# Summing a weight's rows: GpSimd over the loaded chunks and matmuls with ones, in place of a second reading

## The chip, the cores and the metric

One NeuronCore of a Trainium2 chip runs one launch of the kernel. The metric is the device time of a launch in microseconds. Engines are named as in the profile: PE is TensorE's matmul, PEld its weight load, DVE VectorE, ACT ScalarE, POOL GpSimd, SP SyncE (whose queue, SPq, issues the DMAs).

## The reference, cut to what matters

```python
def cond(x, embedding, W0, b0, W1, b1, W2, b2, weight, bias_k):
    h = gelu(embedding @ W0 + b0); h = gelu(h @ W1 + b1)
    att = softmax(h @ W2 + b2)                       # 64 x 8
    agg_w = einsum('bk,koi->boi', att, weight[..., 0])
    agg_b = att @ bias_k
    return einsum('boi,bih->boh', agg_w, x) + agg_b[:, :, None]

def ffn(x, weight, bias, lora_A, lora_B, starts):
    y = einsum('bsd,od->bso', x, weight) + bias      # weight 1024 x 1024
    seg = searchsorted(starts, arange(B), side='right') - 1
    a = clip(seg - 1, 0, 2)
    lo = einsum('bsr,bor->bso', einsum('bsd,brd->bsr', x, lora_A[a]), lora_B[a])
    return y + where(seg > 0, lo, 0)

out = x + ffn(cond(x, ...), ...)                     # x: 64 x 64 x 1024 f32
```

## The kernel before

The work is turned round: the kernel first multiplies `x` by the weight and `lora_A` (together 1072 columns, `COLS`), and then mixes the channels of the product by `agg_w`. `agg_b` is a constant along the hidden axis, so what it contributes through the weight is `agg_b` times the sum of each weight row (and of each row of `lora_A`). These sums are what the change is about.

Every f32 product is made of three matmuls over a high part and a low part (`hi`, `lo`): ScalarE copies a value into the high part, VectorE subtracts it from the value to get the low part. The weight lies in four blocks `(j, half)`, each of four chunks (`HK`) of 128 rows by 536 columns (`HC`), and comes in eight DMAs (`w_raw<-in_wa`, 536 KB, two chunks each). 32 tiles of 128 rows form 16 pairs. The first two pairs are multiplied plainly (`plain(q, n)`, eight steps of 24 matmuls each, line L1166), while the weight is still being split; from pair 2 on a loop runs a scheme with seven products in place of eight (`product`, L1193). For it VectorE makes four sums of weight blocks in place (`w_sum`, L837) and splits them (`t_op_low`, L841).

The order on each engine is written out by hand, and semaphores tie the engines together. In the first 40 us VectorE makes the low parts of the first tiles (`x_first_low`, L824), of the weight's pieces (`w_low`, L831), the four `w_sum`, and, for each result of `plain`, `z_low` (L905) and `p_chain` (L909 to L915). TensorE waits for these: step 0 of a pair for `w_low`, the later steps for `z_low` of the result that they overwrite, and `plain(1, 0)` for `z_low(0, "12")` and its `p_chain`.

The sums are made by a second reading: SyncE loads `lora_A` and the weight row by row (`load_wn`, nine loads into four places of `wn_sb`), ScalarE sums each along the free axis (`sum_wn`, L683 and L685), nine in all, strewn through its order. From `a_sum` VectorE and TensorE make the sums for the adapters (`a_rep`, `abc_ps`, `sum_cases`); a matmul turns `ws_col` (L1275); ScalarE and VectorE split it (`ws_hi`, `ws_lo`, L1044), SyncE writes the three parts to `ws_scratch` and, when they have landed, fills rows of `b_sel` from it (`fill_sums`, L427). The last matmul of each output half (`mix_z`, L1228) reads `b_sel`. SyncE's fills of the other rows of `b_sel` and its loads of `xo` wait for the sums too (`wn_summed`), since `wn_sb` lies in the same memory. GpSimd writes zeros, ones and small constants, and then nothing.

Of the kernel before, what the change touches and what calls it, by code (L numbers as in the profile page):

```python
# [17 lines left out]
LR = NLORA * RANK  # L18
# [67 lines left out]

WN = HID // P
WN_PLACES = 4


def adaln_ffn(nc, x, x_t, cond_pack, b2, mixw, bias_k, wa, up_b, b_rows, w_rows, a_rows, starts, consts, out):
# [14 lines left out]
    with ctx:  # L106
        def sb(name, shape, dt=F32):
            return ctx.enter_context(nc.sbuf_tensor(name, shape, dt))
# [6 lines left out]
        def at(name, shape, place, dt=F32):  # L115
            return nc.alloc_sbuf_tensor_at(name, shape, dt, offset=place)
# [47 lines left out]
        wn_sb = at("wn_sb", [P, WN_PLACES, HID], io_place)  # L164
# [34 lines left out]
        ones = sb("ones", [2, 2 * P])  # L199

# [23 lines left out]
        ws_ps = out_ps[1][0:NCASE * WN, 0:P]  # L224
        tile_ps = [t_ps, spare_ps]
# [7 lines left out]
        wn_in = [sem(f"wn_in{n}") for n in range(WN_PLACES)]  # L233
# [51 lines left out]
        wn_summed = sem("wn_summed")  # L285
# [104 lines left out]
        def _(sp):  # L390
# [8 lines left out]
            def load_wn(n):  # L399
                place = n % WN_PLACES  # L400
                if n >= WN_PLACES:
                    sp.wait_ge(wn_summed, n - WN_PLACES + 1)
                if n == 0:
                    sp.dma_start(wn_sb[0:LR, 0, :], a_rows).then_inc(wn_in[0], 16)
                else:
                    sp.dma_start(wn_sb[:, place, :], w_rows[n - 1]).then_inc(wn_in[place], 16)

# [54 lines left out]
            load_wn(0)  # L462
            load_wn(1)
# [4 lines left out]
            load_wn(2)  # L468
# [12 lines left out]
            load_wn(3)  # L481
# [7 lines left out]
            for n in range(WN_PLACES, WN_PLACES + 2):  # L489
                load_wn(n)  # L490
# [4 lines left out]
            for n in range(WN_PLACES + 2, WN + 1):  # L495
                load_wn(n)
# [8 lines left out]

# [4 lines left out]
            sp.wait_ge(wn_summed, WN)  # L510
# [3 lines left out]
            sp.wait_ge(wn_summed, WN + 1)  # L514
# [68 lines left out]
        @block.gpsimd  # L583
        def _(pool):
            pool.memset(mixw_sb[:], 0.0).then_inc(mixw_cleared, 1)
            pool.memset(diag[:], 1.0).then_inc(consts_begun, 1)
# [12 lines left out]

        @block.scalar  # L600
        def _(act):
# [77 lines left out]
            def sum_wn(n):  # L679
                place = n % WN_PLACES  # L680
                act.wait_ge(wn_in[place], 16 * (n // WN_PLACES + 1))
                if n == 0:
                    act.activation(wn_sb[0:LR, 0, :], wn_sb[0:LR, 0, :], ACT.Copy, accum_out=a_sum[:, 0:1]).then_inc(wn_summed, 1)  # L683
                else:
                    act.activation(wn_sb[:, place, :], wn_sb[:, place, :], ACT.Copy, accum_out=ws_col[:, 0, n - 1:n]).then_inc(wn_summed, 1)  # L685

# [56 lines left out]
            sum_wn(4)  # L743
# [19 lines left out]
            sum_wn(6)  # L763
# [3 lines left out]
            for n in range(7, WN + 1):  # L767
                sum_wn(n)
# [47 lines left out]
        def _(dve):  # L816
# [143 lines left out]
            def sum_cases():  # L960
# [7 lines left out]
                dve.wait_ge(wn_summed, WN + 1)  # L968
# [64 lines left out]
            dve.wait_ge(wn_summed, 1)  # L1033
# [92 lines left out]
        def _(pe):  # L1126
# [141 lines left out]
            for n in range(1, 4):  # L1268
                plain(1, n)
# [91 lines left out]
```

## Time and profile before

| what | before |
|---|---|
| median of 3 runs | 435.41 us (434.39 to 437.03) |
| the profiled execution: time, span | 434.7 us, 433.0 us |
| PE busy | 420.6 us, 97% |
| DVE busy | 319.8 us, 74% |
| ACT busy | 159.7 us, 37% |
| POOL busy | 2.5 us, 1% |
| TensorE's mean granted clock | 0.988 |
| DMA | 76.74 MB, mean 177 GB/s |

The span is the time from the first to the last instruction of the profiled execution; the 1.7 us beside it lie around. Busy time is an average over a start of some 90 us, a long regular part and a short end; the change touches the start, so the rows further down are read by stage.

### The profile page before, as it was taken

To read this page: it belongs to the slowest core of one execution; us is meant where nothing else is said; L and a number is where in the kernel's file an instruction comes from. 1 tells how busy PE (TensorE), PEld (TensorE's weight loads), DVE (VectorE), ACT (ScalarE), POOL (GpSimd) and SP (SyncE) were. 2 spreads that over 40 slices of the span, in tenths; PEclk is the share of its full clock that TensorE was granted. 3 is DMA by queue.
4 is the path that set the end of the run, shared out by engine and by line. 5 is a ranking of instruction groups with operands and counts; after the bars stand their busy time and mean duration, and the time that the engine had idled before them with its cause. 6 is when DMAs were issued, how large, how long until landed. Compare 5 with 4: busy or idle time off the path is not lost.

```text
span 433.0 us, 9683 instructions
## 1 busy us (share of the span) xinstructions
PE 420.6 (97%) x3131; PEld 405.1 (94%) x3131; DVE 319.8 (74%) x604; ACT 159.7 (37%) x302; POOL 2.5 (1%) x12
## 2 busy tenths in 40 slices
PE   5999998999999999999999999999999999999996
PEld 4999996989999999999999999999999999999994
DVE  2897975578696886869687786868678686958665
ACT  4697944214141322424142332514233241413311
POOL 2000000000000000000000000000000000000000
PEclk8899998999999999999999999999999999999999
DMA  7998762855447474463738454463736446374455
GB/s 236 344 332 227 235 175 59 261 158 176 140 167 183 136 227 148 156 170 109 200 114 236 139 188 138 123 202 113 224 136 203 136 139 193 126 190 136 142 165 206
DMA packets 37535, 76.74 MB, mean 177 GB/s; under 512 B 15096, under 2 KB 17308, under 8 KB 37520
## 3 DMA queue, kind: packets, MB, share of 16 engines
q1 hardware_dynamic: 37520, 76.55, 57.7%
q8 instruction: 8, 0.13, 0.1%
q14 instruction: 7, 0.06, 0.0%
HBM read 57.76 MB, written 18.77 MB: 177 GB/s over the span
## 4 chain that ended last, share of the span: by engine, by line
PE 83%; DMA 9%; DVE 3%; ACT 2%; SPq 2%; issue 1%; DVEq 0%; ACTq 0%
PE group_a L1193 37%; PE group_x L1193 27%; PE out_ps L1221 9%; PE out_ps L1228 3%; DMA wn_sb<-in_w_rows 2%; PE group_a L1166 2%; DMA out<-xo 2%; DMA raw<-in_x_t 2%; PE group_x L1166 1%; DMA w_raw<-in_wa 1%; DMA ws_scratch<-ws_lo 1%; DMA b_sel<-ws_scratch 1%; PE t_ps L1210 1%; PE spare_ps L1210 1%; DVE xo L934 1%
## 5 line engine op out<-in xcount | busy, mean ns | idle before, releaser
L1193 PE MATMUL group_a<-wa_hi,xs 128*128 128x268 f32 x896 | 175.8, 287 | 0.0
L1193 PEld LDWEIGHTS group_a<-wa_hi,xs 128*128 128x128 f32 x896 | 143.4, 188 | 1.9
L1193 PE MATMUL group_x<-wa_hi,xs 128*128 128x268 f32 x672 | 132.5, 287 | 0.0
L1193 PE MATMUL group_a<-wa_lo,xs 128*128 128x268 f32 x448 | 128.2, 286 | 0.0
L1193 PEld LDWEIGHTS group_x<-wa_hi,xs 128*128 128x128 f32 x672 | 107.5, 188 | 0.7
L1193 PE MATMUL group_x<-wa_lo,xs 128*128 128x268 f32 x336 | 96.2, 286 | 0.0
L628 ACT ACTIVATE xs<-raw 128x512 fp32r<-128x512 f32 x84 | 52.5, 625 | 96.4 <-PE group_x L1193 58.7
L1193 PEld LDWEIGHTS group_a<-wa_lo,xs 128*128 128x128 f32 x448 | 84.5, 189 | 1.8
L1193 PEld LDWEIGHTS group_x<-wa_lo,xs 128*128 128x128 f32 x336 | 63.3, 188 | 0.7
L636 ACT ACTIVATE z_hi<-u 128x536 fp32r<-128x536 f32 x45 | 29.3, 654 | 93.2 <-PE out_ps L1228 82.3
L864 DVE TENSOR_TENSOR xs<-raw,xs 128x512 fp32r<-128x512 f32 x84 | 57.5, 684 | 1.4 <-ACT xs L628 1.4
L934 DVE TENSOR_TENSOR xo<-out_ps,xo 128x512 f32<-128x512 f32 x64 | 43.6, 684 | 7.6 <-PE out_ps L1228 7.1
L905 DVE TENSOR_TENSOR z_lo<-u,z_hi 128x536 fp32r<-128x536 f32 x45 | 31.9, 708 | 0.7 <-ACT z_hi L636 0.7
L1166 PE MATMUL group_a<-wa_hi,xs 128*128 128x268 f32 x144 | 27.2, 301 | 2.2 <-DVE wa_lo L831 2.2
L1228 PE MATMUL out_ps<-b_sel,t_parts 104*128 104x512 f32 x64 | 25.9, 405 | 3.1 <-DMA b_sel<-ws_scratch 3.1
L922 DVE TENSOR_TENSOR blk_lo<-blk_f,blk_hi 128x128 fp32r<-128x128 f32 x32 | 9.1, 286 | 24.0 <-ACT blk_hi L667 24.0
L1221 PE MATMUL out_ps<-z_hi,blk_hi 128*128 128x512 f32 x64 | 25.8, 404 | 0.8 <-DVE xo L934 0.8
L1221 PE MATMUL out_ps<-z_lo,blk_hi 128*128 128x512 f32 x64 | 25.8, 402 | 0.0
L1221 PE MATMUL out_ps<-z_hi,blk_lo 128*128 128x512 f32 x64 | 25.7, 402 | 0.0
L1166 PEld LDWEIGHTS group_a<-wa_hi,xs 128*128 128x128 f32 x144 | 23.0, 201 | 2.7 <-issue 2.6
L1166 PE MATMUL group_x<-wa_hi,xs 128*128 128x268 f32 x144 | 25.4, 289 | 0.0
L887 DVE TENSOR_TENSOR u<-group_a,u 128x536 f32<-128x536 f32 x14 | 10.0, 716 | 19.8 <-PE group_a L1193 19.8
(129 smaller groups left out, 453.0 us busy)
## 6 DMA issues: line engine op xcount, KB each, us to landing
xo<-in_x SPq DMA_DIRECT2D x32, 512.0 KB, 3.7
out<-xo SPq DMA_DIRECT2D x30, 512.0 KB, 2.7
b_sel<-up_scratch SPq DMA_DIRECT2D x64, 192.0 KB
raw<-in_x_t SPq DMA_DIRECT2D x36, 256.0 KB, 4.5
raw<-in_x_t SPq DMA_DIRECT2D x14, 512.0 KB, 5.4
w_raw<-in_wa SPq DMA_DIRECT2D x8, 536.0 KB, 7.7
wn_sb<-in_w_rows SPq DMA_DIRECT2D x8, 512.0 KB, 5.8
mix_scratch<-mix SPq DMA_DIRECT2D x1, 1024.0 KB, 7.2
```

The costliest lines, as they stand in the source:

```text
L628: act.activation(xs[:, PLACE[name], 0, :], left_raw(name), ACT.Copy).then_inc(xs_hi_ready[name], 1)
L636: act.activation(quad(z_hi, name), source, ACT.Copy).then_inc(z_hi_ready[name], 1)
L864: dve.tensor_tensor(xs[:, place, 1, :], left_raw(name), xs[:, place, 0, :].bitcast(F32), ALU.subtract).then_inc(xs_lo_ready[name], 1)
L887: dve.tensor_tensor(u[:, 0, :, :], acc_a, u[:, 0, :, :], ALU.add).then_inc(u4_made, 1)
L905: dve.tensor_tensor(quad(z_lo, name), source, quad(z_hi, name).bitcast(F32), ALU.subtract).then_inc(z_lo_ready[name], 1)
L922: dve.tensor_tensor(blk_lo[:, i, :], blk_f[:, i, :], blk_hi[:, i, :].bitcast(F32), ALU.subtract).then_inc(blk_lo_ready, 1)
L934: dve.tensor_tensor(xo[:, i, HALVES[h]], out_ps[h][:], xo[:, i, HALVES[h]], ALU.add).then_inc(half_added, 1)
L1166: mm = pe.matmul(group[:, part, 0:PART], xs[:, place, x_part, own], w_part[:, c, cols], start=(j == 0 and c == 0 and k == 0), stop=(j == 1 ...
L1193: mm = pe.matmul(group[:, part, 0:PART], xs[:, place, x_part, own], w_part[:, c, cols], start=(c == 0 and k == 0), stop=(c == HK - 1 and k ...
L1210: pe.matmul(tile_ps[i][0:MISC, 0:P], p_sel[:, i, :], blk_f[:, i, :], start=True, stop=True).then_inc(t_mixed, 1)
L1221: pe.matmul(out_ps[h][:], blk[:, i, :], z[:, i, HALVES[h]], start=k == 0, stop=False)
L1228: pe.matmul(out_ps[h][:], t_parts[0:UP_ROWS, i, :], b_sel[0:UP_ROWS, i, HALVES[h]], start=False, stop=True).then_inc(half_done, 1)
```

## The change

The nine loads of `wn_sb` and ScalarE's nine sums go. GpSimd adds up the chunks of `w_raw` as they land: for each half of the columns the eight chunks become one, `chunk_sum`, in 14 adds of 128x536. Nine fp32 matmuls (`sum_cols`), each with 128 columns of `chunk_sum` as weights (the last 48) and a column of ones as the moving operand, then sum over the partitions and leave the same sums in PSUM, from where two small copies of ScalarE bring them to `a_sum` and `ws_col`. Since `w_sum` overwrites chunks that GpSimd reads, VectorE waits for GpSimd's count before each of the four. The matmul that turns `ws_col` moves from behind `plain(1, 5)` to ahead of it.

```diff
+CHUNK_SUMS = {(0, 0): 3, (1, 0): 7, (0, 1): 10, (1, 1): 14}
...
-        wn_sb = at("wn_sb", [P, WN_PLACES, HID], io_place)
+        chunk_sum = at("chunk_sum", [P, 2, HC], io_place)
...
+        sum_ps = out_ps[1][:, 0:WN + 1]
...
         # SyncE
             load_w(7)
-            load_wn(0)
-            load_wn(1)
...
-            load_wn(2)
...
-            load_wn(3)
...
-            for n in range(WN_PLACES, WN_PLACES + 2):
-                load_wn(n)
...
-            for n in range(WN_PLACES + 2, WN + 1):
-                load_wn(n)
...
             sp.wait_ge(tm_out, 16)
-            sp.wait_ge(wn_summed, WN)
             for i in range(2):
                 sp.dma_start(b_sel[BIAS:UP_ROWS, i, :].bitcast(F32), bias_dram).then_inc(bias_in, 16)
                 fill_ranks(i, i, cases[i])
-            sp.wait_ge(wn_summed, WN + 1)
+
+            sp.wait_ge(cols_summed, 1)
             for i in range(2):
                 load_x(i, i)
...
         # GpSimd
+            pool.memset(one_col[:], 1.0).then_inc(one_col_made, 1)
+            made = 0
+            for b in B_BLOCKS:
+                j, half = b
+                so_far = chunk_sum[:, half, :]
+                for c in range(HK):
+                    for n, piece in enumerate(PIECES):
+                        if piece[0:2] == (b, c):
+                            pool.wait_ge(w_in[n], 16)
+                    chunk = w_raw[:, RAW[b], c, :]
+                    if j == 0 and c == 0:
+                        continue
+                    if made:
+                        pool.wait_ge(chunks_summed, made)
+                    first = w_raw[:, RAW[b], 0, :] if j == 0 and c == 1 else so_far
+                    pool.tensor_tensor(so_far, first, chunk, ALU.add).then_inc(chunks_summed, 1)
+                    made += 1
...
         # ScalarE: the nine sum_wn(n) go, and behind tm_rows()
             tm_rows()
+            act.wait_ge(cols_summed, 1)
+            act.activation(a_sum[:], sum_ps[0:LR, WN:WN + 1], ACT.Copy).then_inc(ws_base_ready, 1)
+            act.activation(ws_col[:, 0, :], sum_ps[:, 0:WN], ACT.Copy).then_inc(ws_base_ready, 1)
...
         # VectorE
             def w_sum(dst, a, b, before):
                 if before:
                     dve.wait_ge(w_sum_ready, before)
+
+                dve.wait_ge(chunks_summed, CHUNK_SUMS[[block for block in B_BLOCKS if RAW[block] == dst][0]])
                 dve.tensor_tensor(w_raw[:, dst, :, :], w_raw[:, a, :, :], w_raw[:, b, :, :], ALU.subtract).then_inc(w_sum_ready, 1)
...
-                dve.wait_ge(wn_summed, WN + 1)
+                dve.wait_ge(ws_base_ready, 2)
...
-            dve.wait_ge(wn_summed, 1)
+            dve.wait_ge(ws_base_ready, 1)
...
         # TensorE
+            def sum_cols():
+                pe.wait_ge(chunks_summed, CHUNK_SUMS[B_BLOCKS[-1]])
+                pe.wait_ge(one_col_made, 1)
+                pe.wait_ge(mix_ready, OG // 2)
+                cols = chunk_sum[:].rearrange("p n c -> p (n c)")
+                for n in range(WN + 1):
+                    own = slice(n * P, min((n + 1) * P, COLS))
+                    mm = pe.matmul(sum_ps[0:own.stop - own.start, n:n + 1], cols[:, own], one_col[:], start=True, stop=True)
+                mm.then_inc(cols_summed, 1)
...
-            for n in range(1, 4):
-                plain(1, n)
+            plain(1, 1)
+            sum_cols()
+            plain(1, 2)
+            plain(1, 3)
             pe.wait_ge(a_rep_ready, 1)
             pe.matmul(abc_ps, a_rep[:], ident[0:LR, 0:LR], start=True, stop=True).then_inc(abc_summed, 1)
             plain(1, 4)
-            plain(1, 5)
             pe.wait_ge(ws_col_ready, 1)
             pe.matmul(ws_ps, ws_col[:].rearrange("p c n -> p (c n)"), ident[:], start=True, stop=True).then_inc(ws_turned, 1)
+            plain(1, 5)
```

VectorE's order where the weight's last pieces are split and the four sums of blocks are made, before (in brackets the semaphores that a row waits for):

```order
L831 TENSOR_TENSOR wa_hi<-w_raw,wa_hi 128x1072 [waits w_hi_ready] x2
L837 TENSOR_TENSOR w_raw<-w_raw 128x2144
L1007 TENSOR_TENSOR agg_b_lo<-t_ps,agg_b_hi 64x64 [waits agg_b_hi_ready]
L905 TENSOR_TENSOR z_lo<-group_a,z_hi 128x536 [waits z_hi_11]
L831 TENSOR_TENSOR wa_lo<-w_raw,wa_hi 128x1072 [waits w_hi_ready] x2
L905 TENSOR_TENSOR z_lo<-group_x,z_hi 128x536 [waits z_hi_21]
L837 TENSOR_TENSOR w_raw<-w_raw 128x2144 [waits w_sum_ready] x2
```

and after, at the same place:

```order
L824 TENSOR_TENSOR wa_hi<-w_raw,wa_hi 128x1072 [waits w_hi_ready] x2
L832 TENSOR_TENSOR w_raw<-w_raw 128x2144 [waits chunks_summed]
L1002 TENSOR_TENSOR agg_b_lo<-t_ps,agg_b_hi 64x64 [waits agg_b_hi_ready]
L900 TENSOR_TENSOR z_lo<-group_a,z_hi 128x536 [waits z_hi_11]
L824 TENSOR_TENSOR wa_lo<-w_raw,wa_hi 128x1072 [waits w_hi_ready] x2
L900 TENSOR_TENSOR z_lo<-group_x,z_hi 128x536 [waits z_hi_21]
L832 TENSOR_TENSOR w_raw<-w_raw 128x2144 [waits chunks_summed,w_sum_ready] x2
```

Nothing moved on VectorE; the sums of blocks gained the wait for GpSimd's count, and everything behind them stands behind that wait.

TensorE's order around `plain(1, 0)` and `plain(1, 1)` after the change (`p_sel` is `p_chain`'s result, `out_ps<-one_col,chunk_sum` the new matmuls):

```order
L1161 MATMUL group_a<-wa_hi,xs 128x268 [waits p_ready0,z_lo_12,x0_lo]
L1205 MATMUL spare_ps<-blk_f,p_sel 96x128 [waits agg_b_lo_ready,mix_ready,blk_in1,p_ready1]
L1205 MATMUL t_ps<-blk_f,p_sel 96x128 [waits agg_b_lo_ready,mix_ready,blk_in0,p_ready0]
L1161 MATMUL group_x<-wa_hi,xs 128x268 [waits p_ready1,z_lo_22,x0_lo]
L1253 MATMUL out_ps<-one_col,chunk_sum 128x1 [waits mix_ready,one_col_made,chunks_summed]
L1253 MATMUL out_ps<-one_col,chunk_sum 128x1 x7
L1253 MATMUL out_ps<-one_col,chunk_sum 48x1
L1161 MATMUL group_a<-wa_hi,xs 128x268 [waits x0_lo]
```

Before, the row of `plain(1, 2)` (the last one here) stood directly behind those of `plain(1, 1)`; now the nine small matmuls stand between.

## Rows read from the trace of the kernel before

**Rows 1.** Windows (us, then busy and count: PE, PEld, DVE, ACT, POOL; PEclk; DMA).

```profile
10.00:24.00 14.00, 13.67 (x85) 13.08 (x86) 12.47 (x24) 9.84 (x17) 0.00 (x0) 0.84 1.07 331
24.00:47.00 23.00, 22.89 (x180) 22.47 (x179) 19.58 (x26) 19.61 (x32) 0.00 (x0) 1.00 0.95 294
47.00:66.00 19.00, 19.00 (x151) 18.46 (x150) 15.74 (x26) 11.60 (x17) 0.00 (x0) 1.00 0.58 169
...
90.00:140.00 50.00, 50.00 (x378) 48.53 (x378) 38.19 (x76) 16.58 (x34) 0.00 (x0) 1.00 0.55 164
```

**Rows 2.** PE's waits up to 110 us: us in total, times, longest.

```profile
PE out_ps L1228 <- DMA b_sel<-ws_scratch: 3.1, 2, 2.1
```

**Rows 3.** The chain that ended last, 30 to 92 us: start, us, what.

```profile
31.97 8.57 DMA wn_sb<-in_w_rows
...
62.04 4.51 DMA ws_scratch<-ws_lo
...
67.16 1.56 DMA b_sel<-ws_scratch
```

**Rows 4.** PE in order of time: start, us, instruction; brackets: idle before.

```profile
69.00 0.64 PE L1228 MATMUL out_ps<-b_sel,t_parts 104*128 104x512 f32 x1 [2.11 <-DMA b_sel<-ws_scratch]
...
72.42 0.45 PE L1228 MATMUL out_ps<-b_sel,t_parts 104*128 104x512 f32 x1
72.71 0.39 PE L1221 MATMUL out_ps<-z_hi,blk_hi 128*128 128x512 f32 x1
...
73.64 0.29 PE L1193 MATMUL group_a<-wa_hi,xs 128*128 128x268 f32 x1
```

**Rows 5.** Windows again, the stretch behind the first wait.

```profile
69.00:72.40 3.40, 3.40 (x8) 2.66 (x9) 1.64 (x3) 0.96 (x2) 0.00 (x0) 0.52 0.09 19
```

**Rows 6.** The second reading: the tile's instructions (ns min/median/max), the page's DMA issues.

```profile
L685 ACT ACTIVATE wn_sb<-wn_sb x8: 1038/1046/1060, 30.8 to 55.3; 128x1024 f32<-128x1024 f32 x8
...
wn_sb<-in_w_rows SPq DMA_DIRECT2D x8, 512.0 KB, 5.8
```

**Rows 7.** PE in order of time, fp32 matmuls of two passes each.

```profile
76.63 0.38 PE L1210 MATMUL spare_ps<-blk_f,p_sel 128*96 128x128 f32 x2
76.84 0.38 PE L1210 MATMUL t_ps<-blk_f,p_sel 128*96 128x128 f32 x2
```

**Rows 8.** POOL in order of time.

```profile
0.79 0.95 POOL L585 MEMSET mixw_sb<- 128x1024 f32 x1 [0.29 <-POOLq L1354]
...
2.84 0.31 POOL L597 MEMSET blk_f<- 128x256 f32 x1
```

**Rows 9.** The chain that ended last, first 10 us.

```profile
1.70 6.05 DMA w_raw<-in_wa
```

**Rows 10.** Instructions that read the weight's pieces (ns min/median/max, first to last start).

```profile
L612 ACT ACTIVATE wa_hi<-w_raw x8: 1080/1086/1097, 7.8 to 23.9; 128x1072 fp32r<-128x1072 f32 x8
L831 DVE TENSOR_TENSOR wa_lo<-w_raw,wa_hi x6: 1258/1263/1275, 8.9 to 27.0; 128x1072 fp32r<-128x1072 f32 x6
```

**Rows 11.** DVE by line, 7.75 to 25.75 us: busy us, mean ns, idle before.

```profile
L831 DVE TENSOR_TENSOR wa_lo<-w_raw,wa_hi 128x1072 fp32r<-128x1072 f32 x4 | 5.0, 1269 | 1.8 <-ACT wa_hi L612 1.7
L831 DVE TENSOR_TENSOR wa_hi<-w_raw,wa_hi 128x1072 fp32r<-128x1072 f32 x2 | 2.5, 1271 | 0.0
L837 DVE TENSOR_TENSOR w_raw<-w_raw 128x2144 f32<-128x2144 f32 x1 | 2.4, 2384 | 0.0
L824 DVE TENSOR_TENSOR xs<-raw,xs 128x512 fp32r<-128x512 f32 x3 | 2.1, 685 | 1.0 <-ACT xs L607 1.0
...
L1001 DVE TENSOR_TENSOR up_lo<-up_raw,up_hi 128x392 fp32r<-128x392 f32 x1 | 0.6, 566 | 0.2 <-ACT up_hi L723 0.2
```

**Rows 12.** DVE, then PE, in order of time, around `plain(1, 0)`.

```profile
38.35 0.72 DVE L905 TENSOR_TENSOR z_lo<-group_a,z_hi 128x536 fp32r<-128x536 f32 x1 [1.42 <-ACT z_hi L636]
...
39.46 0.26 DVE L915 TENSOR_TENSOR p_sel<-p_sum,const_all 128x96 f32<-128x96 f32 x1
...
40.45 3.12 PE L1166 MATMUL group_a<-wa_hi,xs 128*128 128x268 f32 x24
```

More of the change, by code:

```diff
@@ L87, with adaln_ffn @@
 WN = HID // P
-WN_PLACES = 4
-def adaln_ffn(nc, x, x_t, cond_pack, b2, mixw, bias_k, wa, up_b, b_rows, w_rows, a_rows, starts, consts, out):
+CHUNK_SUMS = {(0, 0): 3, (1, 0): 7, (0, 1): 10, (1, 1): 14}
+def adaln_ffn(nc, x, x_t, cond_pack, b2, mixw, bias_k, wa, up_b, b_rows, starts, consts, out):
     F32 = mybir.dt.float32
@@ L199, in adaln_ffn @@
         ones = sb("ones", [2, 2 * P])
+        one_col = sb("one_col", [P, 1])
         const_all = sb("const_all", [P, sum(CONST_PARTS.values())])
@@ L232, in adaln_ffn @@
         w_in = [sem(f"w_in{n}") for n in range(len(PIECES))]
-        wn_in = [sem(f"wn_in{n}") for n in range(WN_PLACES)]
         cond_in = sem("cond_in")
@@ L283, in adaln_ffn @@
         mix_ready = sem("mix_ready")
-        wn_summed = sem("wn_summed")
+        chunks_summed = sem("chunks_summed")
+        one_col_made = sem("one_col_made")
+        cols_summed = sem("cols_summed")
+        ws_base_ready = sem("ws_base_ready")
         a_summed = sem("a_summed")
@@ L397, in load_w @@
                 sp.dma_start(w_raw[:, RAW[j, half], c:c + PIECE_KC, :], wa[B_BLOCKS.index((j, half))][:, c:c + PIECE_KC, :]).then_inc(w_in[n], 16)
[L399 to L406, printed above, removed]
             def load_blk(j, i):
@@ L677, in evict_mix @@
                                mix_ps[n][:].rearrange("p (o t) -> p o t", t=TILES), ACT.Copy).then_inc(mix_ready, 1)
[L679 to L685, printed above, removed]
             def tm_rows():
@@ L734, in _ @@
             evict_mix(3)
-            for n in range(3):
-                sum_wn(n)
             x_first_high(1, 0)
             t_op_high(T1, 1)
-            sum_wn(3)
             plain_high("12", acc_a, plain_by(0, 0, 1, 1))
@@ L742, in _ @@
             x_first_high(1, 2)
-            sum_wn(4)
             plain_high("22", acc_x, plain_by(0, 1, 1, 1))
@@ L753, in _ @@
             tm_rows()
+            act.wait_ge(cols_summed, 1)
+            act.activation(a_sum[:], sum_ps[0:LR, WN:WN + 1], ACT.Copy).then_inc(ws_base_ready, 1)
+            act.activation(ws_col[:, 0, :], sum_ps[:, 0:WN], ACT.Copy).then_inc(ws_base_ready, 1)
             act.wait_ge(plain_done, plain_by(1, 1, 0, 1))
             t_op_high(T3, 2)
-            sum_wn(5)
             t_op_high(T4, 4)
@@ L762, in _ @@
             act.activation(u[:, 0, :, :], acc_a, ACT.Copy).then_inc(c12_made, 1)
-            sum_wn(6)
             act.wait_ge(mix_out, 16)
@@ L766, in _ @@
             act.activation(c22_raw[:], acc_x, ACT.Copy).then_inc(c22_made, 1)
-            for n in range(7, WN + 1):
-                sum_wn(n)
             left_high_first("A11", 0, 0)
@@ L1347 @@
         "b_rows": layout(i["L0_ffn_lora_B"], (NLORA, WN, P, RANK), (2, 1, 0, 3)).reshape(P, WN, LR),
-        "w_rows": i["L0_ffn_weight"].reshape(WN, P, HID),
-        "a_rows": i["L0_ffn_lora_A"].reshape(LR, HID),
         "starts": i["L0_ffn_lora_start_indices"].reshape(1, NLORA + 1),
```

## The prediction

> **What bounds the kernel now.** I read the busy time by stage first, then what TensorE waits for, then the chain of work that ended last, and last the rows around each wait. By stage TensorE is the bound: 13.67 of 14 us, 22.89 of 23 and 19.00 of 19 us busy up to 66 us, and VectorE is the next busiest, 12.47 of 14 and 19.58 of 23 us, while GpSimd has no instruction at all [rows 1]. So in the stage that the change touches there are two engines with little room, and one that is idle. Once it has started, TensorE waits in the first 110 us for one thing, `b_sel<-ws_scratch`, which brings the weight's sums: twice, 3.1 us together, 2.1 the longer, so 1.0 the other [rows 2]. The chain shows how the sums get there: the second reading of the weight (`wn_sb`, 8.57 us of one transfer on the chain), much later `ws_lo` goes out to `ws_scratch` (4.51 us to land) and comes back into `b_sel` (1.56 us) [rows 3]. The longer wait, 2.11 us, ends at 69.00 [rows 4]. It costs more than its length: from 69.00 to 72.40 the granted clock is 0.52, that is 1.2 instead of 2.4 GHz [rows 5], and eight matmuls take the 3.42 us to 72.42, where the four from 72.71 to 73.64 are 0.233 us apart [rows 4]; at that pace eight take 1.87, so 1.55 us are lost. What the change can win lies here: 2.11 + 1.55 + 1.0 = 4.66 us, 1.1% of the execution.
>
> **What it removes.** Nine loads, eight of 512 KB, and nine sums of 1.05 us on ScalarE [rows 6]. ScalarE is busy 19.61 of 23 us and then 11.60 of 19 [rows 1], TensorE more, so the sums themselves are not the bound; removing them is costed at nothing beyond the two waits. SyncE loses nine issues and its waits on the sums, so the fills of `b_sel` with `up_scratch` and the load of `xo`, which stand behind those waits, go out earlier. That leaves the way of `ws_scratch` emptier; between 0 and some 2 us of its 4.51 can go.
>
> **What it adds to TensorE.** Nine fp32 matmuls with one moving column, two passes each, so that the loading of 128 columns of weights sets the pace. The nearest rows are the matmuls with `p_sel`: 0.21 us from the first to the second, for two passes with 96 columns, each listed with 0.38 [rows 7]. That bounds the nine between 9 x 0.21 = 1.9 and 9 x 0.38 = 3.4 us; I take 2.2, near the start-to-start distance, since this is what the next matmul waits for. They stand after `plain(1, 1)`, where TensorE has no free time (19.00 of 19), so all of it is on the path. The matmul that turns the sums only moves ahead of `plain(1, 5)`: no cost.
>
> **What it adds to GpSimd.** 14 adds of 128x536 f32. No add is in the trace. GpSimd's memsets give a price per element: 0.95 us for 1024 and 0.31 for 256, so 0.83 ns an element and 0.10 fixed [rows 8]; one stream of 536 costs 0.55, and two inputs and an output in turn 3 x 0.45 + 0.10 = 1.45. I take 1.1, just above the middle, since each add also waits by semaphore for the one before: 14 x 1.1 = 15.4 us (7.7 to 20.3). The Trainium skill (GPSIMD Engine Reference, section 3.1) gives 4497 ns for an fp32 add of 2048 elements, by which I estimate 1.18 us here and 16.5 in all; no run here shows it yet, and the sum below would end 1.1 us higher by it. They start when the first piece of the weight lands, 1.70 + 6.05 = 7.75 us [rows 9].
>
> **What this does to VectorE.** It now waits before each `w_sum` for the adds that read the same chunk (3, 10, 14, 7 of them). Behind it are queued the splits of the next pieces, `z_lo` and `p_chain`, and TensorE waits for all of those. If the engines work side by side, the adds keep up with the pieces: ScalarE starts on the last one at 23.9 [rows 10], and its two adds end by 23.9 + 2.2 = 26.1, ahead of the `w_sum` that wants them; the waits then cost nothing. The question is whether they do work side by side on one memory. In the trace ScalarE's `L612` and VectorE's `L831` read `w_raw` at the same time, and each keeps its length within 0.02 us (1.08 to 1.10, 1.26 to 1.28) [rows 10]. By that row alone the adds would cost VectorE nothing, and the time would be the first rival's. Against it stands the Trainium skill (SBUF — State Buffer, "Who interferes with whom"): a VectorE instruction with two operands in SBUF and a GpSimd instruction that reads SBUF exclude each other, the later one waiting for the whole of the earlier. By that rule the sum comes out as my forecast; no row here has GpSimd reading beside VectorE, so the trace neither agrees nor denies.
>
> The price of taking turns, from rows: between 7.75 and 25.75 us VectorE's instructions with two operands in SBUF take 5.0 + 2.5 + 2.4 + 2.1 + 0.6 = 12.6 us [rows 11], which leaves 18.0 - 12.6 = 5.4 us in which an add can run for free. The other 15.4 - 5.4 = 10.0 us VectorE waits. Its bounds are 0 (side by side) and 20.3 (dear adds, nothing beside). Up to `plain(1, 0)` VectorE has slack: it sits idle 1.42 us before `z_lo` at 38.35, and its last part for that product ends at 39.46 + 0.26 = 39.72, 0.73 before TensorE starts at 40.45 [rows 12]. So TensorE is 10.0 - 1.42 - 0.73 = 7.85 us late there.
>
> I take turns for the likeliest because the bounds are far apart and little of the way is enough. The rest of the change brings 4.66 - 2.2 = 2.5 us; with the slack of 2.15, VectorE may lose 4.6 us before the kernel is slower, and 6.8 before it is so by over 0.5%, of at most 20.3. A third of the way decides.
>
> **The sum.** Against the profiled execution, 434.7 us (span 433.0 and 1.7 around it; the median of the runs is 435.41, 0.7 more): TensorE late by VectorE's turns +7.85; the low clock after a wait of over 2 us, once, at the price read above, +1.55; the nine matmuls +2.2; the first wait for `b_sel` gone -2.11, and its low clock -1.55; the second wait gone -1.0. Together +6.9, which gives 441.6. The waits go because TensorE arrives 11.6 us later at 69 us while VectorE, and with it `ws_lo`, is late by about 10. Behind 90 us TensorE has no wait left (50.00 of 50 us busy) [rows 1], so nothing of this comes back.
>
> **The rivals.**
> First, side by side, and faster: for it the two engines that read one tile unhindered [rows 10]. +2.2 - 2.11 - 1.55 - 1.0 = -2.5, or -1.5 if the second wait, which hangs on the transfers ahead of it, stays: 432.2 to 433.2, say 432.6. It decides as long as VectorE's loss is under its slack of 2.15.
> Second, half of it: an add slows VectorE without stopping it, a loss of 5.0 us. TensorE is 2.85 late, without a wait long enough for the clock: +2.85 + 2.2 - 4.66 = +0.4, 435.1.
> Third, dear adds: 1.45 us each, 20.3 - 5.4 = 14.9 us lost, 12.75 at TensorE: +12.75 + 1.55 + 2.2 - 4.66 = +11.8, 446.5. Against it: it needs three streams strictly in turn.
> Fourth, the change does not bring what it says: `ws_lo` keeps its place in VectorE's order, so without turns the sums may reach `b_sel` as late as before. TensorE, 2.2 later, then loses the first wait anyway, and the second stays: -1.5 at best, 0 if the low clock stays too: 433.2 to 434.7.
>
> **How the numbers follow.** Turns 0.54, side by side 0.21, half 0.12, dear adds 0.07, no gain 0.06. About 0.5% (2.2 us) is what a measurement of this kernel can tell from no change. Faster by more: half of the first rival and a little, 0.12. Within: the other half, the second and fourth, and the cheap end of turns, 0.26. Slower: 0.62. Predicted 441.6; turns alone span 438 (adds of 0.85) to 445. The range reaches from the first rival's 432.4 to 445.0, and leaves out its lowest part and the dear adds.
>
> **What would show it.** GpSimd's 14 adds: about 1.1 us each and apart by an instruction of VectorE, the last ending past 33 us; side by side they end at 26 to 28. VectorE: gaps of about an add before `L831` and `L824` (turns), or the same starts as before (side by side), or longer instructions (half). TensorE: waits for `wa_lo` and `z_lo` between 12 and 45 us with a low clock after the longest, nine matmuls of 2.2 us together, no wait at the first `b_sel`. It is wrong if VectorE's splits keep their times, or if the nine matmuls cost 3 us or more.

## The result and the profile after

The changed kernel takes 442.07 us (median of 4 runs, 441.6 to 444.21) against 435.4 (434.39 to 437.03) for the kernel before: 1.0169 times as long, with a 95% interval of 1.0146 to 1.0192, so about 7 us, or 1.7%, slower. Its profiled execution took 441.65 us with a span of 439.6, 6.6 more than before.

By stage (columns as in [rows 1]), TensorE is no longer busy throughout while the weight is being split:

```profile
10.00:24.00 14.00, 10.04 (x46) 9.77 (x47) 12.63 (x16) 7.39 (x13) 13.33 (x7) 0.62 1.06 335
24.00:47.00 23.00, 20.89 (x141) 19.94 (x140) 22.86 (x18) 10.48 (x12) 12.45 (x7) 0.91 0.41 105
47.00:66.00 19.00, 19.00 (x156) 18.77 (x155) 15.36 (x26) 11.75 (x20) 0.00 (x0) 1.00 0.37 101
66.00:90.00 24.00, 23.97 (x176) 22.39 (x175) 18.07 (x35) 9.16 (x20) 0.00 (x0) 1.00 0.46 150
```

TensorE loses 13.67 - 10.04 = 3.6 us of work in the first stretch and 2.0 in the second, and gains 3.1 from 66 to 90 us (23.97 busy for 20.85 before), where it stood waiting before. VectorE is busy 22.86 of 23 us and yet gets through 18 instructions where it did 26; GpSimd, idle before, is busy 25.8 us.

What TensorE waits for up to 115 us (columns as in [rows 2]; the first product's wait for `wa_lo` was there before, 2.2 us too):

```profile
PE t_ps L1229 <- DVE att_rep L982: 3.5, 1, 3.5
PE group_a L1161 <- DVE wa_lo L824: 2.2, 1, 2.2
PE group_a L1161 <- issue: 2.1, 1, 2.1
```

Both waits for `b_sel` [rows 2] are gone. In their place stands one of 3.5 us for `att_rep`, which VectorE makes between two splits, and one of 2.1 us ahead of `plain(0, 4)`. The releaser of the second is listed as "issue", but it ends at 36.91, and VectorE's `z_low(0, "11")`, for which that step waits, had ended at 36.11 + 0.70 = 36.81, as the last of these rows shows. VectorE in order of time (columns as in [rows 12]):

```profile
17.58 1.15 DVE L982 TENSOR_SCALAR att_rep<-expd,exp_inv 64x128 f32<-64x128 f32 x1
...
36.11 0.70 DVE L900 TENSOR_TENSOR z_lo<-group_a,z_hi 128x536 fp32r<-128x536 f32 x1
```

VectorE by line, 7.75 to 39.95 us (columns as in [rows 11]):

```profile
L824 DVE TENSOR_TENSOR wa_lo<-w_raw,wa_hi 128x1072 fp32r<-128x1072 f32 x6 | 8.8, 1497 | 1.7 <-ACT wa_hi L618 1.7
L817 DVE TENSOR_TENSOR xs<-raw,xs 128x512 fp32r<-128x512 f32 x3 | 4.2, 1400 | 1.0 <-ACT xs L613 1.0
L824 DVE TENSOR_TENSOR wa_hi<-w_raw,wa_hi 128x1072 fp32r<-128x1072 f32 x2 | 3.6, 1832 | 0.0
L832 DVE TENSOR_TENSOR w_raw<-w_raw 128x2144 f32<-128x2144 f32 x1 | 3.5, 3537 | 0.0
L941 DVE SCALAR_TENSOR_TENSOR row_masks<-const_all,starts_f,over 128x32 f32<-128x32 f32 x2 | 1.5, 817 | 0.0
L941 DVE SCALAR_TENSOR_TENSOR row_masks<-const_all,starts_f,under 128x32 f32<-128x32 f32 x1 | 1.4, 1402 | 0.0
L938 DVE TENSOR_SCALAR over<-const_all,starts_f 128x32 f32<-128x32 f32 x1 | 1.3, 1333 | 0.0
L934 DVE CAST starts_f<-starts_i 128x4 f32<-128x4 int32 x1 | 1.3, 1300 | 0.0
```

The small ones of these in the kernel before, from the same view, 7.75 to 29.2 us:

```profile
L946 DVE SCALAR_TENSOR_TENSOR row_masks<-const_all,starts_f,over 128x32 f32<-128x32 f32 x2 | 0.4, 261 | 0.0
L987 DVE TENSOR_SCALAR att_rep<-expd,exp_inv 64x128 f32<-64x128 f32 x1 | 0.3, 280 | 0.0
L946 DVE SCALAR_TENSOR_TENSOR row_masks<-const_all,starts_f,under 128x32 f32<-128x32 f32 x1 | 0.3, 265 | 0.0
L943 DVE TENSOR_SCALAR over<-const_all,starts_f 128x32 f32<-128x32 f32 x1 | 0.2, 233 | 0.0
L939 DVE CAST starts_f<-starts_i 128x4 f32<-128x4 int32 x1 | 0.2, 162 | 0.0
```

The stops stand inside the instructions' lengths, not in gaps between them. Against these rows and [rows 10, 11] VectorE's instructions are longer by 1.4 + 1.1 (L824) + 2.1 (L817) + 1.15 (L832) + 2.2 (`row_masks`) + 1.1 (`over`) + 1.1 (the cast) + 0.9 (`att_rep`) = 11.0 us. A cast of four columns is stopped for as long (1.14 us) as a subtraction of 2144 (1.15). `z_lo`, which has one operand in PSUM, keeps its 0.70.

GpSimd's adds (L603) and the nine matmuls (L1253) by tile (columns as in [rows 6]), and then the chain that ended last, 30 to 100 us (as in [rows 3]):

```profile
L1253 PE MATMUL out_ps<-one_col,chunk_sum x18: 166/250/250, 56.7 to 58.6; 128*128 128x1 f32 x16, 128*48 128x1 f32 x2
L603 POOL TENSOR_TENSOR chunk_sum<-chunk_sum,w_raw x12: 1318/1882/4168, 9.3 to 33.8; 128x536 f32<-128x536 f32 x12
```

```profile
34.80 2.12 issue
36.91 4.67 PE group_a L1161 x24
41.58 3.02 PE group_x L1161 x24
...
58.75 3.15 PE group_a L1161 x24
```

The adds are themselves stretched, to a median of 1.88 us and at most 4.17, and the last ends at 37.1. The chain runs over TensorE from 36.91 on without a gap of any size. The first step after the wait takes 4.67 us where the next takes 3.02. The granted clock by windows says why (columns as in [rows 5]):

```profile
16.00:20.00 4.00, 1.12 (x4) 1.03 (x5) 3.96 (x5) 2.23 (x3) 3.78 (x3) 0.71 1.18 227
20.00:24.00 4.00, 4.00 (x20) 4.00 (x19) 3.73 (x6) 1.92 (x4) 3.86 (x2) 0.50 1.02 358
36.00:40.00 4.00, 3.09 (x18) 3.12 (x19) 4.00 (x6) 0.00 (x0) 1.12 (x1) 0.77 0.78 169
40.00:44.00 4.00, 4.00 (x29) 4.00 (x28) 3.97 (x3) 2.32 (x2) 0.00 (x0) 0.80 0.47 101
```

The clock fell to 1.2 GHz (0.50) behind the wait of 3.5 us, and again behind that of 2.1 us (0.50 from 39 to 41 us). Here is how late TensorE is against the kernel before, by the starts in order of time: 36.91 against 28.41 at `plain(0, 4)` (+8.5), 41.37 against 31.56 one step on (+9.8), 50.36 against 40.45 at `plain(1, 0)` (+9.9), 53.68 against 44.12 (+9.6), 58.68 against 47.17 behind the nine matmuls (+11.5), 77.61 against 66.03 at the first mix (+11.6), 81.56 against 73.64 behind it (+7.9), 96.71 against 90.08 behind the second wait's place (+6.6). The span ends 6.6 later.

### The profile page after: what moved, and what is told of

Same layout as the page of the kernel before. It is cut to its first block, busy times and chain, and to the rows that moved or that the text cites. A ratio compares the mean times of both kernels' runs of the same rounds, so it can differ in the third digit from the quotient of the medians.

```text
span 439.6 us, 9720 instructions
## 1 busy us (share of the span) xinstructions
PE 424.9 (97%) x3149; PEld 409.9 (93%) x3149; DVE 330.3 (75%) x604; ACT 150.5 (34%) x286; POOL 30.4 (7%) x27
## 4 chain that ended last, share of the span: by engine, by line
PE 94%; DVE 2%; DMA 1%; issue 1%; ACT 1%; SPq 0%; DVEq 0%
PE group_a L1188 38%; PE group_x L1188 28%; PE out_ps L1216 10%; PE group_x L1161 6%; PE group_a L1161 5%; PE out_ps L1223 3%; DMA w_raw<-in_wa 1%; PE t_ps L1205 1%; DVE xs L817 1%; PE spare_ps L1205 1%; DVE wa_lo L824 0%; PE spare_ps L1240 0%; PE out_ps L1253 0%; PE out_ps L1240 0%; DVE xo L929 0%
## 5 line engine op out<-in xcount | busy, mean ns | idle before, releaser
L1188 PE MATMUL group_x<-wa_hi,xs 128*128 128x268 f32 x672 | 132.5, 287 | 0.0
L1161 PE MATMUL group_x<-wa_hi,xs 128*128 128x268 f32 x144 | 27.7, 305 | 0.0
L603 POOL TENSOR_TENSOR chunk_sum<-chunk_sum,w_raw 128x536 f32<-128x536 f32 x12 | 25.0, 2083 | 1.3
```

What stands on the lines that cost most here:

```text
L603: pool.tensor_tensor(so_far, first, chunk, ALU.add).then_inc(chunks_summed, 1)
L1161: mm = pe.matmul(group[:, part, 0:PART], xs[:, place, x_part, own], w_part[:, c, cols], start=(j == 0 and c == 0 and k == 0), stop=(j == 1 ...
L1188: mm = pe.matmul(group[:, part, 0:PART], xs[:, place, x_part, own], w_part[:, c, cols], start=(c == 0 and k == 0), stop=(c == HK - 1 and k ...
```

## The experiments

All but the last two start from the changed kernel. Ratios are against the kernel before, with 95% intervals. Five of these kernels leave out all or part of the weight's sums: those with own memory, memsets, no adds, half of the adds and copies.

**GpSimd adds in its own memory.** Is it the sharing of `w_raw`, or VectorE's new wait?

```diff
+        own_src = at("own_src", [P, HC], io_place + 2 * HC * 4)
...
-                    chunk = w_raw[:, RAW[b], c, :]
+                    chunk = own_src[:]
...
-                    first = w_raw[:, RAW[b], 0, :] if j == 0 and c == 1 else so_far
+                    first = own_src[:] if j == 0 and c == 1 else so_far
...
-                dve.wait_ge(chunks_summed, CHUNK_SUMS[[block for block in B_BLOCKS if RAW[block] == dst][0]])
```

> The changed kernel with the 14 adds at the same moments and of the same size, but over a tile of zeros that no other engine touches, and without VectorE's wait for GpSimd before the sums of blocks. The weight's sums come out as zeros, so this part of the result is left out. Turns (the two engines exclude each other whatever the tile): as the changed kernel, 441 to 443 us, VectorE's instructions from 8 to 38 us lengthened by about 1.1 us where an add is under way, z_lo of result 12 near 48 us. Rival, it is the sharing of w_raw (two readers of one tile): about 433. Rival, it is the new wait before the sums of blocks: about 433.

Measured: 443.15 us, 1.0176 (1.0147 to 1.0206). VectorE by line, 7.75 to 40 us:

```profile
L828 DVE TENSOR_TENSOR wa_lo<-w_raw,wa_hi 128x1072 fp32r<-128x1072 f32 x6 | 8.6, 1463 | 1.4 <-ACT wa_hi L622 1.2
...
L941 DVE TENSOR_SCALAR over<-const_all,starts_f 128x32 f32<-128x32 f32 x1 | 1.3, 1331 | 0.0
```

The same stops without a shared tile and without the wait: it is neither. What is left is that GpSimd reads and writes memory at all; the next experiment takes the reading away.

**GpSimd only writes.** 14 memsets in place of the adds.

```diff
-                    pool.tensor_tensor(so_far, first, chunk, ALU.add).then_inc(chunks_summed, 1)
+                    pool.memset(chunk_sum[:], 0.0).then_inc(chunks_summed, 1)
...
-                dve.wait_ge(chunks_summed, CHUNK_SUMS[[block for block in B_BLOCKS if RAW[block] == dst][0]])
```

> The changed kernel with 14 memsets of 128x1072 (by GpSimd's price of 0.83 ns an element about 1.0 us each) in place of the 14 adds, waiting for the same pieces of the weight; the weight's sums come out as zeros, and VectorE's wait before the sums of blocks is left out. Turns at the reading of SBUF: GpSimd only writes, so VectorE's subtractions keep 1.26 and 0.69 us, and the time is that of the change without its adds, 432 to 433.5. Rival, any work of GpSimd holds VectorE up: about 14 x 1.0 us less what is free, 438 to 442.

Measured: 434.63 us, 0.998 (0.9959 to 1.0). GpSimd works 13.9 us there, and VectorE (to 30 us) has the lengths of before:

```profile
L603 POOL MEMSET chunk_sum<- 128x1072 f32 x14 | 13.9, 993 | 10.5 <-DMA w_raw<-in_wa 10.0
```

```profile
L824 DVE TENSOR_TENSOR wa_lo<-w_raw,wa_hi 128x1072 fp32r<-128x1072 f32 x6 | 7.4, 1266 | 1.3 <-ACT wa_hi L618 1.2
...
L981 DVE TENSOR_SCALAR att_rep<-expd,exp_inv 64x128 f32<-64x128 f32 x1 | 0.3, 300 | 0.0
```

So GpSimd's writing alone costs VectorE nothing (`att_rep`, at 14.58, lies in a run of four memsets from 12.77 to 16.97). The time is 1.1 us above the expected 432 to 433.5; in the trace a low clock behind the nine matmuls takes 4.69 - 2.97 = 1.7 us, which the last section comes back to.

**No adds beside VectorE.** Two adds ahead of the weight's arrival, with the nine matmuls and the rest of the change in place.

```diff
+            pool.memset(own_src[:], 0.0).then_inc(chunks_summed, 1)
+            pool.wait_ge(chunks_summed, 1)
+            for n in range(2):
+                pool.tensor_tensor(chunk_sum[:, n, :], own_src[:], own_src[:], ALU.add).then_inc(chunks_summed, 1)
...
-            made = 0
-            for b in B_BLOCKS:
...
-                    made += 1
...
-                pe.wait_ge(chunks_summed, CHUNK_SUMS[B_BLOCKS[-1]])
+                pe.wait_ge(chunks_summed, 3)
```

> The changed kernel without adds beside VectorE: GpSimd makes two adds of 128x536 on zeros before 6.5 us, when VectorE is idle, and none after; the sums come out as zeros. All else of the change stays: no second reading, nine matmuls with ones, the moved matmul. Turns: what is left is the gain, -1.5 to -2.5 us, 432.2 to 433.2, and each of the two adds alone takes 0.9 to 1.3 us. Rival, the nine matmuls or the moved order make the kernel slow: 437 or more.

Measured: 433.83 us, 0.9974 (0.995 to 0.9997). GpSimd in order of time, and what TensorE waits for:

```profile
3.48 2.12 POOL L588 TENSOR_TENSOR chunk_sum<-own_src 128x536 f32<-128x536 f32 x2
```

```profile
PE out_ps L1210 <- DMA b_sel<-ws_scratch: 1.4, 1, 1.4
```

An add alone takes 1.06 us. Without the adds the change gains a little: 0.26%, or 1.1 us; the time is 0.6 us above the expected range. The first wait for `b_sel` is gone, the second stays, with 1.4 us. The sums are not ready sooner on VectorE: `ws_lo` starts at 61.18, where before it started at 60.84. What is shorter is the transfer behind it, 1.48 us where before it took 4.51 [rows 3], and TensorE comes to the first mix 1.55 us later, at 67.58 for 66.03. The transfer, from the chain that ended last (columns as in [rows 3]):

```profile
62.40 1.48 DMA ws_scratch<-ws_lo
```

The loads of `xo` go out at 54.83 here, 6.7 us ahead of `ws_scratch`, where before they went out at 59.37, 1.8 ahead of it. That this is what shortens the transfer, as the prediction argued, was not tried by itself.

**Half of the adds.** Only those of the first two blocks, the last at 23 us.

```diff
-            for b in B_BLOCKS:
+            for b in B_BLOCKS[0:2]:
...
-                dve.wait_ge(chunks_summed, CHUNK_SUMS[[block for block in B_BLOCKS if RAW[block] == dst][0]])
+                dve.wait_ge(chunks_summed, min(7, CHUNK_SUMS[[block for block in B_BLOCKS if RAW[block] == dst][0]]))
```

> The changed kernel with only the 7 adds of the first half of the columns (the second half of chunk_sum is zeros, so half of the weight's sums is left out); they end by about 23 us. Turns: what VectorE loses goes with the adds. Up to the seventh add the changed kernel's VectorE is 4.1 us late (attention's product at 21.64 against 17.54), TensorE waits 3.5 us for the attention weights, runs the next product at the low clock (+2.4), and no second stop follows: TensorE about 6 us late instead of 10, 437 to 439.5. Rival, the adds cost by a fixed stop at the start or by the wait before the sums of blocks: 434 or less, or 441 and more.

Measured: 439.65 us, 1.0103 (1.0065 to 1.0141). VectorE in order of time:

```profile
17.68 1.15 DVE L984 TENSOR_SCALAR att_rep<-expd,exp_inv 64x128 f32<-64x128 f32 x1
...
23.34 0.16 DVE L936 CAST starts_f<-starts_i 128x4 f32<-128x4 int32 x1
```

The stops end with the adds, and the loss falls from 1.69% to 1.03%, just above the expected range. The way to TensorE is another here: it does not wait ahead of `plain(0, 4)`, and the 5.1 us by which it starts that step late (33.53 for 28.41) come in the main from the wait for `att_rep`, 2.8 us, and a clock of 0.50 behind it (20 to 22 us).

**The masks later.** The cast, `over` and the masks take four stops for 1.3 us of work; here they stand behind the fourth `w_sum`, when the adds should be over.

```diff
-            make_masks()
             w_low(4)
...
             w_sum(T4, T4, T2, 3)
+            make_masks()
```

> The changed kernel, with VectorE's five short instructions for the masks (32 columns or fewer) behind the last sum of blocks, when GpSimd is done. In the changed kernel they take 1.30, 0.24, 1.33, 1.40 and 1.55 us together where before they took 0.16, 0.24, 0.23, 0.27 and 0.42. Turns by whole instructions: each stop lasts as long as an add, however short VectorE's instruction is, so moving them saves up to 4.5 us of stops on VectorE, part of which comes back at the longer ones: TensorE's wait at 36.9 and its low clock go, 438 to 440. Rival, a shared rate (an instruction is slowed in proportion to what it reads): 64 to 128 bytes of a partition cost nothing, no change, 441.5 to 443.

Measured: 442.48 us, 1.0157 (1.011 to 1.0204): not to be told from the change. VectorE in order of time:

```profile
23.68 4.27 DVE L824 TENSOR_TENSOR wa_hi<-w_raw,wa_hi 128x1072 fp32r<-128x1072 f32 x2 [0.40 <-ACT wa_hi L618]
27.88 3.51 DVE L832 TENSOR_TENSOR w_raw<-w_raw 128x2144 f32<-128x2144 f32 x1
...
32.18 3.87 DVE L824 TENSOR_TENSOR wa_lo<-w_raw,wa_hi 128x1072 fp32r<-128x1072 f32 x2
...
40.82 2.39 DVE L832 TENSOR_TENSOR w_raw<-w_raw 128x2144 f32<-128x2144 f32 x1 [1.31 <-POOL chunk_sum L603]
```

The masks keep their old lengths, but the adds that went between them now stop the splits (3.87 for a pair that takes 2.70 in the changed kernel), and the later `w_sum` waits 1.31 us for GpSimd, whose adds last until 40.7. I had expected the saved stops to stay saved; most of them are paid elsewhere, since the adds have to be over before `w_sum`. TensorE no longer waits ahead of `plain(0, 4)`, as expected, but it waits 2.3 us for `p_sel` ahead of `plain(1, 0)`, which starts at 48.65, 1.7 earlier than in the changed kernel. In this trace these 1.7 us go at the step behind the nine matmuls, which takes 4.68 for 3.15 at a low clock (columns as in [rows 5]); at the first mix TensorE is only 0.1 us ahead (77.51 for 77.61).

```profile
59.00:61.00 2.00, 2.00 (x11) 2.00 (x10) 1.71 (x1) 2.00 (x2) 0.00 (x0) 0.50 0.92 319
```

So part of why the move brought nothing is this clock and not the stops; whether it fell in the other executions too is not known.

**Halves of the adds.** 28 adds of 128x268, on the thought that a shorter add stops VectorE for less.

```diff
-                    pool.tensor_tensor(so_far, first, chunk, ALU.add).then_inc(chunks_summed, 1)
-                    made += 1
+                    for cols in (slice(0, PART), slice(PART, HC)):
+                        pool.tensor_tensor(so_far[:, cols], first[:, cols], chunk[:, cols], ALU.add).then_inc(chunks_summed, 1)
+                    made += 2
...
-                dve.wait_ge(chunks_summed, CHUNK_SUMS[[block for block in B_BLOCKS if RAW[block] == dst][0]])
+                dve.wait_ge(chunks_summed, 2 * CHUNK_SUMS[[block for block in B_BLOCKS if RAW[block] == dst][0]])
```

> The changed kernel with 28 adds of 268 columns in place of 14 of 536: the same sums. Turns by whole instructions: a stop lasts at most one add, now about 0.6 instead of 1.1 us; VectorE has about the same number of instructions that can be stopped, some more of them are, so it loses 6 to 8 instead of 11 us: 438 to 440.5. Rival, a shared rate: the same bytes, the same loss, 441.5 to 443.5. Rival, GpSimd holds on to the memory over its own queue: 442 or more.

Measured: 446.53 us, 1.0268 (1.0225 to 1.0312). VectorE in order of time, and what TensorE waits for most:

```profile
20.91 0.73 DVE L935 CAST starts_f<-starts_i 128x4 f32<-128x4 int32 x1
...
30.73 0.70 DVE L901 TENSOR_TENSOR z_lo<-group_a,z_hi 128x536 fp32r<-128x536 f32 x1
...
44.10 2.39 DVE L833 TENSOR_TENSOR w_raw<-w_raw 128x2144 f32<-128x2144 f32 x1 [6.23 <-POOL chunk_sum L604]
```

```profile
PE group_a L1162 <- DVE p_sel L911: 5.7, 1, 5.7
```

A stop is shorter, 0.57 us at the cast, and `z_lo` comes 5.4 us earlier than in the changed kernel. But each add still waits for its own turn, the row of adds lasts until 44.0 us (37.1 in the changed kernel), and a `w_sum` waits 6.23 us for it. The expectation missed this: the loss went over to GpSimd and became the wait that the change had added.

**GpSimd reads one input.** Copies in place of adds, to learn whether it takes two inputs of GpSimd's to stop VectorE.

```diff
-                    pool.tensor_tensor(so_far, first, chunk, ALU.add).then_inc(chunks_summed, 1)
+                    pool.tensor_copy(so_far, chunk).then_inc(chunks_summed, 1)
```

> The changed kernel with GpSimd's 14 adds replaced by 14 copies of the same chunks (one input from memory in place of two, so chunk_sum ends as the last chunk and the rows of sums are wrong); waits and all else as in the changed kernel. Theory, any instruction of GpSimd that reads takes turns with VectorE by whole instructions: VectorE's lengthened instructions are the same ones (the cast, over, the masks, att_rep, L817, L824, L832), each longer by one copy, which is read from the trace; at 0.55 to 0.8 us a copy some ten stops make 5.5 to 8 us, TensorE is 3 to 6 late at plain(0, 4), and the time is 436 to 440. Rival, it is the second input of GpSimd's add that meets VectorE's second input: VectorE keeps its lengths (the cast 0.16, over 0.23, L824 1.27) and the time is 433.5 to 435, as with the memsets.

Measured: 433.92 us, 0.9976 (0.9952 to 1.0001). GpSimd by tile, and VectorE by line, 7.75 to 30 us:

```profile
L603 POOL COPY chunk_sum<-w_raw x14: 631/896/4975, 8.0 to 29.9; 128x536 f32<-128x536 f32 x14
```

```profile
L824 DVE TENSOR_TENSOR wa_lo<-w_raw,wa_hi 128x1072 fp32r<-128x1072 f32 x6 | 8.3, 1417 | 2.2 <-ACT wa_hi L618 2.1
...
L934 DVE CAST starts_f<-starts_i 128x4 f32<-128x4 int32 x1 | 0.6, 598 | 0.0
```

One input is enough: the cast takes 0.60 for 0.16, `under` 0.67 for 0.24, and a copy takes up to 4.98 us, its own wait included. The theory's stops came, its time did not, which is the rival's: the stops are some 0.45 us each and add up to about 2.5 (0.9 at L824's first six, 0.4 each at L817, the cast and `under`, 0.3 in the rest). Of these 0.7 fall behind the `z_lo` that `plain(0, 4)` waits for; the 1.8 ahead of it are less than the 2.5 us by which that `z_lo` was early in the kernel before (25.88 against 28.41).

**The waits for the sums taken away without GpSimd.** From the kernel before: ScalarE's sums 5 to 8 earlier, VectorE's `sum_cases` and `ws_lo` ahead of splits that are wanted later, the matmul that turns the sums ahead of `plain(1, 5)`.

```diff
+            sum_wn(5)
...
+            sum_wn(6)
+            sum_wn(7)
...
+            sum_wn(8)
             t_op_high(T4, 4)
...
-            for n in range(7, WN + 1):
-                sum_wn(n)
...
+            sum_cases()
...
-            sum_cases()
...
-            left_low(PLAIN_PAIRS, "A11")
-            left_sum(PLAIN_PAIRS, "S2")
...
+            left_low(PLAIN_PAIRS, "A11")
+            left_sum(PLAIN_PAIRS, "S2")
...
-            plain(1, 5)
...
+            plain(1, 5)
```

> The kernel before, with the second reading, reordered: ScalarE makes the sums of rows 5 to 8 in its free time ahead of 53 us, VectorE makes the adapters' sums ahead of its first x sums and ws_lo ahead of the split of A11, and the matmul that turns the sums stands ahead of plain(1, 5). If the cost before lay in the late end of this chain, ws_lo ends near 59 instead of 61.1 us, the sums land in b_sel before TensorE is there at 66.9, the first wait (2.11), its low clock (1.55) and perhaps the second wait (1.0) go: 430.5 to 432. If instead the transfer of ws_scratch is what is long, the wait shrinks by the 2 us at most and the clock may stay low: 432 to 434.

Measured: 432.14 us, 0.9924 (0.9903 to 0.9945). `ws_lo` starts at 59.2, as expected, and one wait for `b_sel` is left:

```profile
PE out_ps L1228 <- DMA b_sel<-ws_scratch: 1.7, 1, 1.7
```

It is the second, at 87.28, and the chain there leads from `b_sel` back to `out<-xo` (4.92 us): SyncE stands before the load of the next `xo` until the old one is stored, and the refill of `b_sel` stands behind that load. So the last kernel adds one swap:

```diff
+                refill(q, 1)
                 reload_x(q, 1)
-                refill(q, 1)
```

> The reordered kernel before (e6), where a wait of 1.7 us for the second fill of b_sel was left, with SyncE's fill of the second tile's rows ahead of its reload of xo, which waits 4.9 us for a store. If the store is what the fill stands behind, it is issued some 4 to 6 us earlier, the wait goes: 1.0 to 1.7 us less than e6, 430.5 to 431.2. If later reloads of xo come late by it, as 432 or more.

Measured: 430.37 us, 0.9891 (0.9858 to 0.9923). In its trace TensorE waits for `b_sel` no more up to 115 us:

```profile
PE t_ps L1140 <- ACT h L709: 2.1, 1, 2.1
PE group_a L1166 <- DVE wa_lo L831: 1.0, 1, 1.0
```

The span is 428.8 us, 4.2 under that of the kernel before, of the 4.66 at which the prediction put the two waits. This kernel is faster than the one before and the changed one.

## Why the prediction came out as it did

**The mechanism, turns, was there.** GpSimd's reading instructions and VectorE's wait for each other's end: stops of about 1.1 us with adds, none with memsets that only write, shorter ones with copies. With this the traces agree with the rule of the Trainium skill (SBUF — State Buffer, "Who interferes with whom") that the prediction set against [rows 10], a VectorE instruction with two operands in SBUF against a GpSimd instruction that reads; they go further than the rule as the prediction put it, since a cast with one operand was stopped too. [Rows 10] showed ScalarE beside VectorE, and this said nothing of GpSimd. The first rival, side by side, fell with the first experiment; its time of 432.2 to 433.2 is near what the kernel without adds beside VectorE took, 433.83. The range, 432.4 to 445.0, takes in three of the four rivals as well, so it is the traces and not the time that decide between them. The chances do not quite add up either: half of 0.21 with 0.12 and 0.06 is more than the 0.26 given for a time within 0.5%.

**Which instructions are stopped: missed.** The prediction counted the time outside the instructions with two operands in SBUF as free for adds, 5.4 us. In the trace the cast, `over`, `att_rep` and two of the three masks, together little over a microsecond of work, were stopped too, and about half of the 11.0 us (5.3) was lost there. The masks read two tiles in SBUF and were only left out of the 12.6 us; the cast reads one, `over` and `att_rep` one and a column of scalars. That the total of 10.0 came near 11.0 is luck: the long instructions were overcharged and lost 5.75 us (L824, L817, L832), not 10.0, since adds ran ahead of the short ones instead.

**The price of an add.** 1.1 us was taken; alone it takes 1.06, so the rival of dear adds (1.45) fell. The figure that the prediction estimated from the Trainium skill (GPSIMD Engine Reference, section 3.1), 1.18, is a tenth above this measurement.

**The place of the slack: missed.** The prediction took VectorE's slack at `plain(1, 0)`, 2.15 us. The path was set earlier: in the kernel before, `z_lo` ahead of `plain(0, 4)` ended at 25.18 + 0.70 = 25.88 and TensorE began at 28.41, so the slack there is 2.5; `z_lo` came 10.9 later and TensorE 8.5, for which the sum had 7.85. From there TensorE was so late that at `plain(1, 0)` it waited for nothing.

**The low clock.** Predicted once, for 1.55 us. It came twice. The first time, behind 3.5 us of waiting for `att_rep`, cost nothing, since TensorE would have waited ahead of `plain(0, 4)` anyway; the second cost 9.8 - 8.5 = 1.3 us by the starts, or 4.67 - 3.02 = 1.65 by the chain. The prediction tied the low clock to a wait of over 2 us; the length of the wait alone does not decide it. Behind 1.86 us in the kernel with halved adds the clock fell to 0.50 (33 to 36 us), and behind 2.32 us in the kernel with later masks it stayed at 1.00 (48.65 to 55 us).

**The nine matmuls.** Predicted 2.2; from start to start they take 58.68 - 56.73 = 1.95. A gap of 0.3 us ahead of the matmuls with `p_sel` that the kernel before had is gone, which the sum didn't have. So TensorE is late by 11.5 behind them, where the sum had 11.6, with no term quite right: +8.5, +1.4, -0.35 and +1.95 for 7.85, 1.55, 0 and 2.2. That they make up for each other is luck.

**The two waits.** The first and its low clock brought 11.58 - 7.92 = 3.66, exactly the 2.11 + 1.55 read from [rows 4]; the second brought 7.92 - 6.63 = 1.3 for 1.0. The sum put both down to TensorE's lateness. For the first this is only part of it: TensorE's margin over `ws_lo`, 66.03 - 60.84 = 5.2 us before, was 77.61 - 71.0 = 6.6, and the transfer took 1.5 us for 4.51, 3.0 less, where the prediction allowed up to 2. Why the second went is not shown: with the adds in GpSimd's own memory, where TensorE is as late, 0.3 us of it were left, with memsets and with copies 0.5, without adds 1.4. Where it is left, its chain leads back to the stores `out<-xo`, which the last experiment makes use of.

The fourth rival, no gain, is not refuted. Without adds beside VectorE `ws_lo` came as late as before (61.18 for 60.84), the first wait went, the second stayed, and the time, 433.83, lies within its 433.2 to 434.7, as it said; what it left out is the shorter transfer. The rest of the change so gave 1.1 us and not the 2.5 of the sum.

**A third of the way decides.** It was right that little loss is needed, but less than was said, 6.8 us for half a per cent: with seven adds VectorE was 4.2 us late at `att_diag` (21.72 for 17.54), and the kernel was 1.03% slower, because TensorE waited for `att_rep`, which the prediction did not cost. Copies show the near side: of some 2.5 us lost on VectorE, TensorE saw one wait of 0.3, for `att_rep`.

**What would show it.** The prediction looked for waits of TensorE for `wa_lo` and `z_lo`; the longest was for `att_rep`. It looked for adds of 1.1 us each, and they are listed with a median of 1.88, their own waiting included. It looked for gaps ahead of L831 and L824; the stops are inside the instructions, which are longer by whole adds. Longer instructions were to mean the second rival, half of it; but an add that only slowed VectorE would stretch 2144 columns more than the four of the cast, and both grew by 1.1.

## What to carry to other kernels

An idle GpSimd is not free beside a busy VectorE: in this kernel each add or copy of GpSimd could cost VectorE its whole length, even where VectorE only cast four columns, while VectorE's `z_lo`, with an operand in PSUM, kept its length. So count GpSimd's instructions in that stage and set them against the slack at the first product that waits for VectorE. Moving VectorE's short instructions, or cutting GpSimd's in halves, did not help here: the row of adds had to end before VectorE could go on, and in its trace the first of the two also lost time to a low clock. Where a wait for a side result is the target, first look at where its steps stand in the hand-written orders: reordering took both waits away and brought 1.1%.

## What the hardware did that I had not expected

**GpSimd waits for several of VectorE's instructions.** The turns are not strict: an add took up to 4.17 us (1.06 alone) and a copy 4.98 (0.63 at its shortest), the time of two or three of VectorE's long instructions that stood one behind the other. This is what made the row of 28 halves last until 44 us.

**A low clock without a wait.** In the trace with memsets TensorE was busy all the time around the nine one-column matmuls, 47.48 to 49.43 us, and the granted clock fell behind them all the same (windows, columns as in [rows 5]):

```profile
47.70:49.50 1.80, 1.80 (x18) 1.77 (x17) 1.80 (x2) 0.00 (x0) 0.00 (x0) 1.00 0.73 112
49.50:53.00 3.50, 3.50 (x18) 3.50 (x18) 2.45 (x7) 3.46 (x4) 0.00 (x0) 0.55 0.82 263
```

The step behind them took 4.69 us, where the same 24 matmuls just before the nine took 2.97. It fell in the same place in the trace with later masks (0.50, above). In the changed kernel the clock stayed at 1.00 there (47 to 66 us, above), with the same matmuls, and so it did in the traces of the other five kernels that have them. What tells them apart is left open; it was not tried.
